# Query halves laid out by the PSUM read, and biases added by matmul, in the first stage of a neighbourhood-attention and expert kernel

### Which function is being tuned?

```python
def _ln_c(v, eps=1e-6):
    m = jnp.mean(v, axis=1, keepdims=True)
    s = jnp.var(v, axis=1, keepdims=True)
    return (v - m) / jnp.sqrt(s + eps)
...
B, C, H, W = x.shape            # 2, 256, 56, 56
d = C // NH                     # 256 // 8 = 32
scale = d ** (-0.5)
xh = jnp.transpose(x, (0, 2, 3, 1))
qkv = xh @ w_qkv.T + b_qkv
qkv = qkv.reshape(B, H, W, 3, NH, d).transpose(3, 0, 4, 1, 2, 5)
q = qkv[0] * scale
k = qkv[1]
v = qkv[2]
...
attn = jnp.einsum('bnhwd,bnhiwjd->bnhwij', q, kw)
```

### Which lines change?

The two query chunks are written contiguously, in tile order, and PSUM is read at a stride of 8 elements instead; VectorE's seven operations for a query chunk become one. Query and value biases are added by one more matmul for each accumulation (bf16 rows that hold the bias in three parts, against a constant 1/32); key biases stay with ScalarE and VectorE. The values are split straight from PSUM by ScalarE and VectorE, in two halves, without the fp32 copy in SBUF; GpSimd no longer takes part in that. ScalarE's second W1 operation moves behind the value copies. The bias rows are made by VectorE before the first pass.

```diff
+        def chunk(ps, m):
+            return ps[:, m, 0:BAND].rearrange("p (r t w) -> p r w t", r=QR, t=COLS) if m < 2 else ps[:, m, 0:BAND]
+        def kept(buf, s, m):
+            return buf[:, s, m, :].rearrange("p (r w t) -> p r w t", r=QR, t=COLS) if m < 2 else buf[:, s, m, :]
+        def v_part(s, b, n):
+            return v_sb[:, s, 2 * b * HP:2 * (b + 1) * HP, n * (2 * HD + 2):n * (2 * HD + 2) + 2 * HD]
+        def v_sum(b):
+            return ps_v[0:QT, b, :].rearrange("p (a d) -> p a d", d=2 * HD)
...
# VectorE, step
                         if m < 2:
-                            for t in range(COLS):
-                                low = dve.scalar_tensor_tensor(
-                                    by_tile(o_lo, s, m)[:, :, t, :],
-                                    by_row(ps_q[:, m, 0:BAND])[:, :, t, :], b,
-                                    by_tile(o_hi, s, m)[:, :, t, :],
-                                    ALU.add, ALU.subtract)
+                            low = dve.tensor_tensor(kept(o_lo, s, m), chunk(ps_q, m), kept(o_hi, s, m), ALU.subtract)
...
-                    dve.wait_ge(v_used, 1)
-                    dve.sem_inc(v_used, -1)
-                    for t in range(0, TPG, 2):
-                        dve.wait_ge(v_ok, t // 2 + 1)
-                        add = dve.tensor_tensor(v_f[:, s, t:t + 2, :],
-                                                ps_v[0:QT, t // 2, :].rearrange("p (t c) -> p t c", t=2),
-                                                b_v[:, :].rearrange("p (a c) -> p a c", a=1).to_broadcast([QT, 2, C]),
-                                                ALU.add)
-                        add.then_inc(vf_ok if t else v_read, 1)
+                    for b in range(2):
+                        dve.wait_ge(vh_ok, b + 1)
+                        dve.tensor_tensor(v_part(s, b, 1), v_sum(b), v_part(s, b, 0), ALU.subtract).then_inc(vl_ok, 1)
...
# VectorE, once, behind low_half(0)
+                def bias_rows():
+                    link(dve.tensor_scalar(b_f[:, 0:C], b_f[:, 0:C], HD ** -0.5, None, ALU.mult), 1)
+                    dve.memset(b_rows[96:128, :], 0.0)
+                    dve.memset(even[:, :], 1.0 / 32)
+                    for n in range(3):
+                        link(dve.tensor_copy(b_part[:, :], b_f[:, :]), 2 * n + 2)
+                        last = dve.tensor_copy(b_rows[32 * n:32 * n + 32, :], b_part[32 * n:32 * n + 32, :])
+                        if n < 2:
+                            link(dve.tensor_tensor(b_f[:, :], b_f[:, :], b_part[:, :], ALU.subtract), 2 * n + 3)
+                    last.then_inc(even_ok, 1)
...
# ScalarE, step
-                        act.activation(by_tile(o_hi, s, m), by_row(ps_q[:, m, 0:BAND]), ACT.Identity,
-                                       bias=b_qk[:, m:m + 1]).then_inc(qh_ok, 1)
+                        if m < 2:
+                            act.copy(kept(o_hi, s, m), chunk(ps_q, m)).then_inc(qh_ok, 1)
+                        else:
+                            act.activation(kept(o_hi, s, m), chunk(ps_q, m), ACT.Identity,
+                                           bias=b_qk[:, m:m + 1]).then_inc(qh_ok, 1)
...
-                    split_w1(s, e)
+                    w1_high(s, e)
...
-                    act.wait_ge(vf_ok, 1)
-                    act.sem_inc(vf_ok, -1)
-                    act.copy(v_sb[:, s, :, 0:2 * HD], v_f[:, s].rearrange("p t (h d) -> p (t h) d", h=HP)
-                             ).then_inc(vh_ok, 1)
+                    for b in range(2):
+                        act.wait_ge(v_ok, b + 1)
+                        act.copy(v_part(s, b, 0), v_sum(b)).then_inc(vh_ok, 1)
+                    act.sem_inc(v_ok, -2)
+                    w1_scaled(s)
...
# GpSimd, each pass
-                        pool.tensor_tensor(v_sb[:, s, :, 2 * HD + 2:VW],
-                                           v_f[:, s].rearrange("p t (h d) -> p (t h) d", h=HP),
-                                           v_sb[:, s, :, 0:2 * HD], ALU.subtract).then_inc(v_out, 1)
-                        split_w1(s, i + 1, False)
+                        split_w1(s, i + 1)
...
# TensorE, step
+                        if m < 2:
+                            pe.matmul(ps_q[:, m, 0:BAND], b_rows[:, m * 128:(m + 1) * 128], even[:, :], start=True, stop=False)
...
+                    pe.wait_ge(v_free, 1)
+                    pe.sem_inc(v_free, -1)
                     for t in range(TPG):
+                        out = ps_v[0:QT, t // 2, (t % 2) * C:(t % 2 + 1) * C]
+                        pe.matmul(out, even[:, 0:QT], b_rows[:, C:2 * C], start=True, stop=False)
```

More of the change, by code:

```diff
@@ L69, in key_col, with stage_a @@
     return min(max(QC * t - HALF, 0), W - KCOL)
[L72 to L78, removed]
+def stage_a(nc, x, wqkv, bqk, brow, rpb, w1, ident, rpb_pad, rpb_cols, qk_hi, qk_lo, v_rows, bias, w1s):
     with ExitStack() as c:
@@ L91, in stage_a @@
         b_qk = sb("a_b_qk", [128, 4], F32)
-        b_v = sb("a_b_v", [QT, C], F32)
+        b_f = sb("a_b_f", [128, 2 * C], F32)
+        b_part = sb("a_b_part", [128, 2 * C], BF16)
+        b_rows = sb("a_b_rows", [128, 2 * C], BF16)
+        even = sb("a_even", [128, BAND], BF16)
         eps = sb("a_eps", [QT, 1], F32)
@@ L103, in stage_a @@
         o_lo = sb("a_o_lo", [128, 2, 4, BAND], F16)
-        v_f = sb("a_v_f", [QT, 2, TPG, C], F32)
         v_sb = sb("a_v", [QT, 2, TPG * HP, VW], F16)
@@ L115, in stage_a @@
         w_ok = sem("a_w_ok")
-        b_ok = sem("a_b_ok")
         x_in = [sem(f"a_x_in{i}") for i in range(2)]
@@ L129, in stage_a @@
         v_ok = sem("a_v_ok")
-        v_read = sem("a_v_read")
-        vf_ok = sem("a_vf_ok")
         vh_ok = sem("a_vh_ok")
+        vl_ok = sem("a_vl_ok")
+        v_free = sem("a_v_free")
         v_out = sem("a_v_out")
-        v_used = sem("a_v_used")
+        b_step = sem("a_b_step")
+        even_ok = sem("a_even_ok")
         w1_ld = [sem(f"a_w1_ld{i}") for i in range(2)]
@@ L186, in _ @@
                 sp.dma_start(b_qk[:, :], bqk).then_inc(consts, 16)
-                sp.dma_start(b_v[:, :], bv.to_broadcast([QT, C])).then_inc(consts, 16)
+                sp.dma_start(b_f[:, :], brow.to_broadcast([128, 2 * C])).then_inc(consts, 16)
                 load(1, BAND)
@@ L215, in _ @@
                 dve.sem_inc(stored_lo[1], 16)
-                dve.sem_inc(v_used, 2)
+                dve.sem_inc(v_free, 1)
                 def normalise(s):
@@ L252, in step @@
                         dve.wait_ge(qh_ok, m + 1)
-                        b = b_qk[:, m:m + 1]
                         if m < 2:
-                            for t in range(COLS):
-                                low = dve.scalar_tensor_tensor(
-                                    by_tile(o_lo, s, m)[:, :, t, :],
-                                    by_row(ps_q[:, m, 0:BAND])[:, :, t, :], b,
-                                    by_tile(o_hi, s, m)[:, :, t, :],
-                                    ALU.add, ALU.subtract)
-                        else:
-                            low = dve.scalar_tensor_tensor(o_lo[:, s, m, :], ps_q[:, m, 0:BAND], b, o_hi[:, s, m, :],
-                                                           ALU.add, ALU.subtract)
+                            low = dve.tensor_tensor(kept(o_lo, s, m), chunk(ps_q, m), kept(o_hi, s, m), ALU.subtract)
+                        else:
+                            low = dve.scalar_tensor_tensor(kept(o_lo, s, m), chunk(ps_q, m), b_qk[:, m:m + 1],
+                                                           kept(o_hi, s, m), ALU.add, ALU.subtract)
                         if m == 0 and not last:
@@ L271, in step, with link @@
                         low_half(1 - s)
-                    dve.wait_ge(v_used, 1)
-                    dve.sem_inc(v_used, -1)
-                    for t in range(0, TPG, 2):
-                        dve.wait_ge(v_ok, t // 2 + 1)
-                        add = dve.tensor_tensor(v_f[:, s, t:t + 2, :],
-                                                ps_v[0:QT, t // 2, :].rearrange("p (t c) -> p t c", t=2),
-                                                b_v[:, :].rearrange("p (a c) -> p a c", a=1).to_broadcast([QT, 2, C]),
-                                                ALU.add)
-                        add.then_inc(vf_ok if t else v_read, 1)
-                    dve.sem_inc(v_ok, -2)
+                    for b in range(2):
+                        dve.wait_ge(vh_ok, b + 1)
+                        dve.tensor_tensor(v_part(s, b, 1), v_sum(b), v_part(s, b, 0), ALU.subtract).then_inc(vl_ok, 1)
+                    dve.sem_inc(vh_ok, -2)
+                    dve.wait_ge(vl_ok, 2)
+                    dve.sem_inc(vl_ok, -2)
+                    dve.sem_inc(v_out, 1)
+                    dve.sem_inc(v_free, 1)
+                def link(ins, n):
+                    ins.then_inc(b_step, 1)
+                    dve.wait_ge(b_step, n)
+                def bias_rows():
[8 more added lines that the diff above has]
```

(44 more changed lines are left out.)

### What does the profiler show before the change?

How to read it: one execution, slowest core, us unless ns; L and a number is a source line. 1 busy time by engine, 2 the same in 40 slices (tenths; PEclk the granted TensorE clock), 3 DMA queues, 4 the chain that set the end, 5 groups by cost and what they waited for, 6 DMA issues and landing times. The chain is left out here.

```text
span 1438.8 us, 38566 instructions
## 1 busy us (share of the span) xinstructions
PE 1172.6 (81%) x12060; PEld 986.1 (69%) x12061; DVE 914.5 (64%) x3298; ACT 689.1 (48%) x1315; POOL 759.3 (53%) x822
## 2 busy tenths in 40 slices
PE   4767654988988866788349999999999999999995
PEld 2545534888888855677337777777777777777774
DVE  6777745988888754766635555565555656565552
ACT  5566643888888754544223333333333333333331
POOL 6233233656666530576725555555555555555555
PEclk9888886999999987777669999999999999999998
DMA  6645538776777635898512222222222222222222
GB/s 164 196 148 183 182 115 190 195 185 181 186 183 185 187 108 186 309 296 269 197 55 36 44 44 44 45 44 44 40 45 45 45 45 45 45 45 45 43 45 26
DMA packets 152162, 169.64 MB, mean 118 GB/s; under 512 B 14286, under 2 KB 144078, under 8 KB 151702
## 3 DMA queue, kind: packets, MB, share of 16 engines
q1 hardware_dynamic: 115942, 131.96, 32.3%
q0 software_dynamic: 21920, 29.38, 11.8%
q10 hardware_dynamic: 14240, 7.55, 2.1%
HBM read 108.22 MB, written 65.49 MB: 121 GB/s over the span
## 5 line engine op out<-in xcount | busy, mean ns | idle before, releaser
L1450 PE MATMUL e_ps_h<-e_xt,w1s 128*128 128x256 f16 x2688 | 320.8, 275 | 29.3 <-DVE e_g_lo L1523 24.9
L1499 ACT ACTIVATE e_gf<-e_ps_h,keep_b 128x256 f32<-128x256 f32 x448 | 203.1, 474 | 267.3 <-PE e_ps_h L1450 267.0
L1465 PE MATMUL e_ps_y<-w2s,e_g_hi 128*128 x1792 | 297.7, 273 | 18.8 <-issue 18.8
L1450 PEld LDWEIGHTS e_ps_h<-e_xt,w1s 128*128 x2688 | 245.8, 98 | 95.3 <-issue 55.5
L813 POOL TENSOR_TENSOR b_p<-b_s,b_p 128x392 f16<-128x392 f32 x196 | 182.6, 932 | 118.6 <-DVE b_p L711 114.8
L1465 PE MATMUL e_ps_y<-w2s,e_g_lo 128*128 x896 | 244.3, 273 | 0.0
L1403 POOL DMA_INDIRECT out<-e_y,e_xg x112 | 180.8, 1614 | 78.4 <-POOLq L1400 44.5
L1523 DVE TENSOR_TENSOR e_g_lo<-e_gf,e_g_hi 128x256 f16<-128x256 f32 x448 | 200.8, 448 | 15.5
L1465 PEld LDWEIGHTS e_ps_y<-w2s,e_g_hi 128*128 128x128 f16 x1792 | 174.8, 98 | 49.9 <-issue 28.2
L1521 DVE CAST e_g_hi<-e_gf 128x256 f16<-128x256 f32 x448 | 138.4, 309 | 54.2 <-ACT e_gf L1499 54.2
L768 ACT ACTIVATE b_s<-b_s,b_neg_max 128x196 f32<-128x196 f32 x392 | 158.5, 455 | 21.3 <-DVE b_neg_max L692 21.1
(11 more groups left out here) (134 smaller groups left out, 1808.9 us busy)
## 6 DMA issues: line engine op xcount, KB each, us to landing
b_v<-v_rows SPq DMA_DIRECT2D x196, 99.5 KB
e_xg<-slots SPq DMA_DIRECT2D x56, 273.0 KB, 2.8
b_k<-qk_hi SPq DMA_DIRECT2D x56, 196.0 KB
a_w_in<-in_w SPq DMA_DIRECT2D x16, 512.0 KB, 3.8
c_w_in<-in_w SPq DMA_DIRECT2D x16, 512.0 KB, 5.5
v_rows<-a_v SPq DMA_DIRECT2D x14, 455.0 KB, 6.3
a_x<-in_x SPq DMA_DIRECT2D x14, 448.0 KB, 5.6
qk_hi<-a_o_hi SPq DMA_DIRECT2D x14, 448.0 KB, 4.6
```

The source lines that it names most:

```text
L1450: mm = pe.matmul(ps_h[:, hc % 4, 0:ST], w1s[:, bass.ds(e, 1), w, a:a + 128].rearrange("p a n -> p (a n)"), xt[:, s, :, 2 * p + k, :], star ...
L1465: mm = pe.matmul(ps_y[:, s, h * C:(h + 1) * C], g[:, s, hc, h * 128:(h + 1) * 128], w2s[:, bass.ds(e, 1), w, a:a + C].rearrange("p a n -> ...
L1499: act.activation(gf[:, hc % 4, :], ps_h[:, hc % 4, 0:ST], ACT.Gelu, bias=b1_sb[:, bass.ds(e * HC + hc, 1)], scale=1.0 / WSCALE).then_inc(g ...
```

### What were the times without the change?

| | |
|---|---|
| Time, median of 3 | 1441.75 us (1439.1 to 1441.77) |
| Profiled execution: time | 1440.63 us |
| Profiled execution: span | 1438.8 us |
| PE busy | 1172.6 us, 81% |
| DVE busy | 914.5 us, 64% |
| ACT busy | 689.1 us, 48% |
| POOL busy | 759.3 us, 53% |
| mean granted TensorE clock | 0.92 |

### What happened to the run time?

Run time went down by 1.6%.

The kernel with the change took 1417.75 us (median of 4 runs, 1412.15 to 1420.68), against 1441.28 us before on the same chip: a ratio of 0.9835, 95% interval 0.9801 to 0.9868. The profiled execution took 1420.68 us with a span of 1418.9 us, 19.9 us less than before.

What follows compares the result with a forecast made beforehand. A chain, no single busy engine, bounds the first stage's 13.70 us pass. Gains of 2.3 us, 30 us in thirteen, less 4 us once: 26 us less at best, 22 expected, so 1420 us, range 1409 to 1436.

Steps and rivals of the forecast that it cites:

- the sizes (0.75 us each): First stage, query chunks: ScalarE's copy falls from about 2.0 to 0.75 us, VectorE's low half from 1.97 us to 736 ns.
- the chain: First stage's 13.70 us pass: normalise, ScalarE's query chunk 0 copy, low half, scale, transposes, value matmuls, VectorE's last operation.
- The strongest way to slower: First stage: strided PSUM reads cost ScalarE and VectorE what scattered writes did, near 1458 us; slower had chance 0.06.
- The clock: PE idle before transposes falls from 3.91 to 2.1 us; a pass gains 2.3 us at 2.4 GHz, otherwise 0.6 to 0.9.
- The sum for a pass: First stage: transposes about 1.6 us earlier, less 0.1 slack, plus 1.3 from value matmuls, written as 2.3 us a pass.
- its two halves: Within a pass: transposes starting about 1.6 us earlier, less 0.1; value matmuls gaining some 1.3 us at 2.4 GHz.
- The 0.8 us for ScalarE's copy of the values: First stage: a new ScalarE copy in front of VectorE's last operation gives back an estimated 0.8 us a pass.
- off the chain: First stage: the saving on query chunk 1 was not counted in the 2.5 us less on the chain.
- The start: Before the first pass: a dozen short VectorE operations for the bias rows cost an estimated 4 us once.
- one pass's 2.3 us: First stage: gain of a pass if 2.4 GHz survives, counted in thirteen passes for 30 us.

Runs made afterwards that it cites:

- the query part alone: Kernel before with only the query layout, query bias matmuls and bias rows at the start, values as before: 1423.44 us, ratio 0.9899.
- the value part alone: Whole change with query layout and query bias matmuls undone; values still split straight from PSUM, value biases by matmul: 1472.29 us, ratio 1.0231.

### Why was the prediction right, and where its terms were off?

- **The main cause of the gain is the query layout.** ScalarE's copy of a query chunk fell from about 2 us to 525 ns, and VectorE's low half from 1.97 us in seven pieces to 0.62 us in one, and a pass of the stage from 13.77 to 11.88 us on average. With the query part alone the kernel took 1423.44 us (0.990 of before), with the value part alone 1472.29 us (1.023). The prediction read the sizes (0.75 us each) and the chain from the trace before, and both held: VectorE's wait for the first query chunk fell from 2.35 to 0.88 us.
- **The strongest way to slower did not occur.** It was that strided PSUM reads would cost what the scattered writes did. The strided copy took 525 ns and the strided low half 620 ns, both less than the contiguous key chunk's (644 and 674 ns).
- **The clock went both ways.** The forecast had 2.3 us a pass if 2.4 GHz survived the shorter idle time ahead of the transposes and 0.6 to 0.9 if not. Measured were passes of 10.89 and 12.90 us in turn, 2.8 and 0.8 us less than 13.70. The idle time was 1.95 and 2.31 us, near the 2.1 forecast. With that idle time filled by nine matmuls whose result nobody reads, the granted clock was 1.00 and the passes took 10.89 and 11.24 us, so 1.66 of the 2.01 us between them were the clock.
- **The sum for a pass did not add up, and its two halves were mis-sized.** The forecast let the transposes start some 1.5 us earlier and gave the value matmuls 1.3 us for the clock; that makes 2.8, not the 2.3 that it wrote. Measured from the begin of a pass (VectorE's first statistics operation), the transposes came after 5.08 us instead of 7.80, so 2.72 us earlier: both savings on the first query chunk are there in full (2.5 forecast). The 0.8 us for ScalarE's copy of the values was taken off in the wrong place, as that copy stands behind the transposes. From the transposes to the next begin a pass then took 5.80 us (in passes of 10.89) or 7.82 us (in passes of 12.90), against 5.90 before. Even at 2.4 GHz the copies, four more matmuls and a gap of VectorE ahead of its next statistics (0.44 or 0.79 us), where the change makes it wait for its own last subtraction, took back all but 0.10 us of what the clock gave.
- **In the old kernel the higher clock was worth 1.0 us of a pass, not 1.3.** This shows in its first pass, whose value matmuls took 0.27 us each. TensorE's timeline before, and then VectorE's:

```profile
24.29 0.96 PE L408 MATMUL a_ps_t<-a_ident,a_xn 112*128 112x112 f32 x8 [0.63 <-PEq L405]
...
25.20 0.27 PE L428 MATMUL a_ps_v<-a_w_hi,a_xt_lo 128*112 128x256 f16 x1
```

```profile
28.00 1.28 DVE L276 TENSOR_TENSOR a_v_f<-a_ps_v,a_b_v 112x512 f32<-112x512 f32 x2
29.19 1.39 DVE L223 BATCH_NORM_STATS2 a_st<-a_x 112x6 f32<-112x256 f32 x4
...
98.29 0.69 DVE L276 TENSOR_TENSOR a_v_f<-a_ps_v,a_b_v 112x512 f32<-112x512 f32 x1 [0.81 <-PE a_ps_v L428]
98.90 1.40 DVE L223 BATCH_NORM_STATS2 a_st<-a_x 112x6 f32<-112x256 f32 x4
```

From the transposes to the next begin that pass took 4.90 us, a later one 5.90 (93.00 to 98.90). VectorE then worked without a gap, where it later waited 0.81 us for TensorE, so its own sequence set the pass. The second query chunk's low half, which the forecast held to be off the chain, was part of that sequence; whether its saving of 1.36 us helped is not shown, as VectorE stands idle for 0.56, 0.23 and 0.53 us behind it in a pass of 10.89 us of the kernel after.
- **The start was mis-sized most.** Making the bias rows was put at 4 us; the first pass began 10.6 us later. 5.0 us of that is one 32-row copy that took 5.27 us instead of 0.28, beside GpSimd's work on W1. With GpSimd made to wait, the copy took 0.28 us and the first pass began at 21.14 us instead of 26.50. Another 0.8 us came from a later arrival of the constants (VectorE's wait for them ended at 10.65 instead of 9.74 us). The remaining 4.8 us are the other operations for the rows, near the 4 forecast.
- **Most of a gain of 10.5 us was not in the sum.** From the last statistics operation to the last value operation the kernel became 7.17 us shorter, and from there to the first attention matmul 3.36; the forecast had one pass's 2.3 us for it. Before, TensorE waited 3.42 us in the last pass for VectorE to read the value tile; with the query part alone that wait was 0.78 us, and 6.27 of the 7.17 us came without the value part. The step to attention came with the value part (0.59 of the 3.36 us without it): before, the values went through ScalarE and GpSimd (1.05 and 2.05 us) ahead of their store, and after, VectorE's operation is the last. TensorE's timeline before:

```profile
203.44 0.46 PE L428 MATMUL a_ps_v<-a_w_hi,a_xt_hi 128*112 128x256 f16 x1 [3.42 <-DVE a_v_f L276]
```

The start cost 6.6 us more than forecast and this stretch gained 8.2 us more, which nearly cancels. So it is partly luck that 1420 us came out within 3 us of the measured 1417.75.
- **What the value part does beside the query part was not foreseen.** By itself it made a pass 2.33 us longer, all of it behind the transposes, where the value matmuls ran at the lower clock for longer, four more stood in the row and ScalarE's copy came ahead of VectorE. Together with the query part it cost nothing per pass (11.88 us against 12.10), and the runs point to GpSimd, whose value operation it takes away. With the query part alone, VectorE's scaling of the next group came early enough to run into GpSimd and took 3.29 us instead of 1.38. Putting GpSimd's W1 operation ahead of its value operation, with the values as before, gave 9.72 to 9.79 us a pass and 1388.98 us; doing the W1 operation twice in the whole change put 0.79 us on a pass. So the query layout was worth more than the change got out of it.

What stays open is why the granted clock falls in one pass and not in the next at nearly the same idle time, and the further 2.73 us between the first attention matmul and the end, which is of the size of the spread between runs (1412.15 to 1420.68 us).

### What carries over to other kernels?

When two engines write and read the same split, lay the order in the PSUM read and keep the SBUF write contiguous: here it made a 2 us copy 0.5 us. When a faster engine moves an operation to another moment, look at what GpSimd does at that moment, though it is off the chain: with the query part alone, reordering its two operations was worth 34 us of 1423. Price one-time work at the start by the slowest neighbour it may meet, not by its mean: here one copy took 5.27 us beside GpSimd and 0.28 without it.

### What did the runs show of the hardware?

VectorE's scaling from SBUF to SBUF stood still while GpSimd worked, and ended 1.1 us after it in a pass of three kernels: at 92.63 us against 91.52 with the query part alone, at 91.71 against 90.58 with GpSimd's two operations reordered, and at 99.71 against 98.59 with the W1 operation done twice. In the view by tile over 60 to 160 us (duration ns as minimum, median, maximum; first and last start), one scaling took 2324 ns at most in the kernel with the query part alone, and 415 in the whole change:

```profile
L252 DVE TENSOR_SCALAR a_xn<-a_x,a_st,a_rs x32: 400/402/2324, 65.7 to 152.8; 112x256 f32<-112x256 f32 x32
```

```profile
L241 DVE TENSOR_SCALAR a_xn<-a_x,a_st,a_rs x33: 404/407/415, 64.7 to 159.9; 112x256 f32<-112x256 f32 x33
```

The Trainium skill, "SBUF — State Buffer", section "Who interferes with whom", says that copies, casts and tensor-scalar operations of VectorE can take the pair of ports it shares with GpSimd, and that the later of the two then waits for the whole instruction. The traces agree: the scaling, the 5.27 us copy and a cast of 9.10 us at the start of the kernel with the W1 operation done twice are of these kinds. Other kinds showed no such delay: the statistics took 1.41 us in the whole change while GpSimd worked from 85.06 us on, and the low half of a query chunk, which reads PSUM, took 0.62 us at 89.14 us in the kernel with the reordered GpSimd operations, whose value operation ran from 88.53 us. GpSimd's spans are rough, so which of the two began first at the start was not read from them.

A scattered 2-byte write, one in every 14 bytes, cost ScalarE about four times as much per element as a contiguous one (up to 2186 ns against 525 ns for 448 elements), while reading PSUM at a step of 32 bytes cost nothing that shows. The Trainium skill, "Advanced Engine Details and Errata", section "Memory Cachelines", says that SBUF accesses which each meet another 16-byte line are slower, which the write agrees with, and that pairs of consecutive elements should be contiguous in PSUM for the best throughput, which these reads by ScalarE and VectorE do not bear out.

TensorE's clock fell with only 1.95 us idle before the transposes in one pass (value matmuls 0.42 us each) and held with 2.31 us in the next (0.27 us). The granted clock of the view does not show every stretch at the lower level: it is 1.00 for the first pass of the kernel before (15.87 to 29.19 us), where the query matmuls started 0.37 us apart until 21.65 us and 0.19 us apart from 21.98 us on.
